# Slot-table filling moved to the third stage, and the second block's tiles in two runs

## The chip, the cores and the metric

The kernel runs on one core of one Trainium2 chip. The metric is device microseconds of one execution. The kernel before takes 806.78 us, the median of 3 runs (805.69 to 811.75). The profiled execution took 807.85 us by the same clock; the trace covers 806.1 us of it, from the first to the last instruction, and that is the time axis of every row below.

## The reference, cut to what matters

32 sequences of 256 tokens with 128 channels pass four layers, each added to its input:

```
x = x + L0_gnn(layernorm(x), adj)      # dense 256x256 adjacency of each sequence
x = x + L0_ffn(layernorm(x))           # 2 of 8 experts per SEQUENCE, 128 -> 256 -> 128, gelu
x = x + L1_gnn(layernorm(x), adj)      # the adjacency again, gate, elu
x = x + L1_ffn(layernorm(x))           # 2 of 8 experts per TOKEN, 128 -> 341 -> 128, silu(h1)*h3
# L1_ffn: top 2 of softmax(x @ router_w.T), renormalised gates; out = sum over both of gate * expert(x)
```

The change concerns the last layer. There each token goes to two experts, so the kernel gathers the tokens of one expert into tiles of 128 rows, runs each tile through its expert, and adds the two results of each token to its residual.

## The kernel before, in words

All data is float32. A token tile is 128 tokens; there are 64, two to a sequence. The 32 sequences are two blocks of 16 (`HB`).

**Stages.** First the first graph layer over all 32 sequences. Then, for each block in turn, the second stage (`ffn0`, the per-sequence experts; 16 ticks) and the third stage (`gnn1`, the second graph layer and the router's logits). The function `over_halves` lays both on one row of ticks; the second block's `ffn0` begins while the first block's `gnn1` ends. Last comes the fourth stage, `ffn1`: 142 tiles (`NG`), 71 (`NGB`) for each block, one tile per step of an unrolled loop, each engine working on a tile of its own age.

**Queues.** SP issues nearly every transfer, strictly in the written order, so a transfer that must wait holds all behind it. In the second stage it issues, for each sequence, four expert weight loads (`load_experts`: W1b L433, W2b L434, twice), each into one of four buffers that the sequence four earlier must have left; in the third stage one load of the transposed adjacency per sequence (`load_adjT`, L441, 256 KB), also four buffers deep. POOL issues the transfers with computed addresses: `dispatch` (L595) writes a token tile's rows to their slots in `slots_dram`, `give` (L640) writes an expert tile's results to `y_dram`.

**The slot table.** Each expert's tokens get consecutive slots, rounded up to whole tiles, so some of the 71 tiles of a block hold empty slots. `load_pad` (L445) fills all slots of a block with a row that marks "nothing" ahead of the dispatch, in four transfers per block (17, 18, 18 and 18 tiles; a tile is 66 KB). They stand among the expert loads of that block's second stage: after those of the seventh, ninth, eleventh and thirteenth sequence. POOL waits for the four landings (`d_pad`) before it dispatches.

**The routing.** The first block's routing runs on DVE (VectorE) between its other work from tick 43 on (`route_probs` to `table_steps`), and it already puts its tiles in two runs: the first 25 tiles (`FULL`) need only the first 16 token tiles, and hold no empty slot. The second block's routing runs inside the first 20 steps of the fourth stage (`second_route`), one piece a step; its end (`q_done`) lets POOL dispatch the second block's rows.

**The sums.** A sequence of the first block is summed during the tiles: from tile 94 (`GIVEN`) on, one sequence every three tiles, two loads of 128 KB from `y_dram` (`load_first_y`, L481), two adds on DVE (`first_sum`, L1344 and L1346) and a store (`store_sum`, L477), all through one set of buffers. The second block's 16 sequences are summed when all 142 tiles have been scattered, two sequences at a time (`load_y` L509 and L510, `last_sum` L1356 and L1358, `store` L849 on ACT's queue).

Of the kernel before, what the change touches and what calls it, by code (L numbers as in the profile page):

```python
# [22 lines left out]
P = 128  # L23
# [39 lines left out]
def build(nc, x, adj, W_rel, b_rel, W_root, g_gamma, g_beta, Wr, br, W1, b1, W2, b2, f_gamma, f_beta,  # L63
# [7 lines left out]
    T = S // P  # L71
# [12 lines left out]
    FULL = -(-(SUB * K * P - E * (P - 1)) // P)  # L84
    NG = BLOCKS * NGB
# [5 lines left out]
    with ctx:  # L91
# [145 lines left out]
        etmp_of = [h[:, SR * 3:SR * 3 + NGB * E].rearrange("p (g e) -> p g e", e=E) for h in b2half]  # L237
# [25 lines left out]
        full_upto = in_xp(E)  # L263
        cnt_i = in_xp(E).bitcast(mybir.dt.int32)
        ya = AJ[:].rearrange("p a t s -> p a (t s)")
        ybb = AT[:].rearrange("p a t s -> p a (t s)")
        z_y1, z_y2, z_sum = ya[:, 0, 0:2 * D], ybb[:, 0, 0:2 * D], ya[:, 1, 0:2 * D]
# [51 lines left out]
        o_in = [sem(f"o_in{i}") for i in range(4)]; o_b = sem("o_b"); o_out = [sem(f"o_out{i}") for i in range(4)]  # L319
        z_in = sem("z_in"); z_b = sem("z_b"); z_out = sem("z_out")  # L320
# [41 lines left out]
        PER_SUM = 3  # L362
        GIVEN = NG - PER_SUM * HB
# [5 lines left out]
        def _(sp):  # L369
# [104 lines left out]
            def store_sum(j):  # L474

                sp.wait_ge(z_b, j * 2 + 2)
                sp.dma_start(out[bass.ds(j, 1)].rearrange("b (p t) c -> p (b t) c", p=P), z_sum.rearrange("p (t c) -> p t c", c=D)).then_inc(z_out, 16)  # L477

            def load_first_y(j):
                for k, ybuf in enumerate((z_y1, z_y2)):  # L480
                    sp.dma_start(ybuf.rearrange("p (t c) -> p t c", c=D), y_dram[j * T * P + k * NT * P:(j + 1) * T * P + k * NT * P].rearrange("(p t) c -> p t c", p=P)).then_inc(z_in, 16)  # L481
            for n in range(NG):
# [6 lines left out]
                load_slots(n)  # L489
                if n >= GIVEN and (n - GIVEN) % PER_SUM == PER_SUM - 1:  # L490
                    j = (n - GIVEN) // PER_SUM
                    if j > 0:
                        store_sum(j - 1)
                    else:
                        for u in range(4):
                            sp.wait_ge(e_sc[u], 16 * len(range(u, NGB, 4)))
                    load_first_y(j)
            store_sum(NTB // 2 - 1)


            for u in range(4):
                sp.wait_ge(e_sc[u], 16 * len(range(u, NG, 4)))
            sp.wait_ge(z_out, 16 * (NTB // 2))

            def load_y(n, u):
                if live(n, 0, NTB // 4):
                    if not isinstance(n, int) or n >= 4:
                        sp.wait_ge(o_out[u], (n - u) * 4)
                    sp.dma_start(ya[:, u].rearrange("p (b t c) -> p b t c", t=T, c=D), y_dram[bass.ds(n * 4 * P + NTB * P, 4 * P)].rearrange("(b p t) c -> p b t c", p=P, t=T)).then_inc(o_in[u], 16)  # L509
                    sp.dma_start(ybb[:, u].rearrange("p (b t c) -> p b t c", t=T, c=D), y_dram[bass.ds(n * 4 * P + (NTB + NT) * P, 4 * P)].rearrange("(b p t) c -> p b t c", p=P, t=T)).then_inc(o_in[u], 16)  # L510
            pipeline(sp, NTB // 4, 0, load_y, peel=4)
# [143 lines left out]
        def _(act):  # L655
# [191 lines left out]
            def store(n, u):  # L847
                act.wait_ge(o_b, n * 2 + 2)
                act.dma_start(out[bass.ds(n * 2 + B // BLOCKS, 2)].rearrange("b (p t) c -> p b t c", p=P), ya[:, u].rearrange("p (b t c) -> p b t c", t=T, c=D)).then_inc(o_out[u], 16)  # L849
            pipeline(act, NTB // 4, 0, store, peel=4)  # L850
            for u in range(4):
                act.wait_ge(o_out[u], 16 * (NTB // 16))
            act.wait_ge(z_out, 16 * (NTB // 2))

        @block.vector
        def _(dve):
# [272 lines left out]
            def slots_split():  # L1129
                R = R_of[0]  # L1130
                qlink_(dve.tensor_tensor(R[5], R[0], R[5], ALU.add))
                qlink_(dve.tensor_tensor(R[1], R[5], ot(cnt[4]), ALU.is_lt))
                qlink_(dve.tensor_tensor(R[1], R[1], ot(cnt[3]), ALU.mult))
# [3 lines left out]
            def counts_first(b):  # L1137
                before(cnt[1], cnt[2], cnt[3])
                qlink_(dve.tensor_scalar(cnt[4], cnt[3], float(P), float(b * NGB * P), ALU.mult, ALU.add))

            def slots_all(b):
                R = R_of[b]
                qlink_(dve.tensor_tensor(R[5], R[5], ot(cnt[4]), ALU.add))
                qlink_(dve.tensor_tensor(R[5], R[0], R[5], ALU.add))
# [13 lines left out]
            def table_after(b):  # L1158
                qlink_(dve.tensor_tensor(etmp_of[b], oe(gidx[:], NGB), ot(cnt[2], NGB), ALU.is_ge))

            def table_expert(b):
                etab_b = etab[:, b * NGB:(b + 1) * NGB]
                qlink_(dve.tensor_reduce(etab_b, etmp_of[b], AX.X, ALU.add))
                qlink_(dve.tensor_scalar(etab_b, etab_b, float(E - 1), None, ALU.min))
# [89 lines left out]
            for t in range(TICKS):  # L1254
# [17 lines left out]
                if t == ROUTING + 5:  # L1272
                    slots_split()
# [10 lines left out]
            def second_route(n):  # L1284
# [20 lines left out]
                elif n == RANKS1 + 4:  # L1305
                    counts_first(1)
                elif n == RANKS1 + 5:
                    slots_all(1)
                elif n in (RANKS1 + 6, RANKS1 + 7):
                    slots_of(1, n - RANKS1 - 6)  # L1310
                elif n == RANKS1 + 8:
                    table_after(1)
                elif n == RANKS1 + 9:
                    table_expert(1)
                elif n == RANKS1 + 10:
                    table_steps(1)


            def ffn1(n, u):
# [15 lines left out]
                if live(n, N_XT, NG):  # L1335
# [3 lines left out]
                    dve.scalar_tensor_tensor(scatter_i[:, bass.ds(m, 1)], isk1[:, v], -float(NT * P), XS[:, v, D + 3:D + 4], ALU.mult, ALU.add).then_inc(e_gate, 1)  # L1339
            def first_sum(j):  # L1340
                dve.wait_ge(z_in, j * 32 + 32)
                if j > 0:
                    dve.wait_ge(z_out, j * 16)
                dve.tensor_tensor(z_sum, z_y1, z_y2, ALU.add).then_inc(z_b, 1)  # L1344
                dve.wait_ge(z_b, j * 2 + 1)
                dve.tensor_tensor(z_sum, z_sum, X[:, j * T:(j + 1) * T, :].rearrange("p t c -> p (t c)"), ALU.add).then_inc(z_b, 1)  # L1346
            for n in range(NG + N_SC):
                ffn1(n, n % UNROLL)
                second_route(n)
                if GIVEN <= n < NG and (n - GIVEN) % PER_SUM == PER_SUM - 2:  # L1350
                    first_sum((n - GIVEN) // PER_SUM)


            def last_sum(n, u):
                dve.wait_ge(o_in[u], (n - u) * 8 + 32)
# [282 lines left out]
```

## Time and profile before

| | |
|---|---|
| median of 3 runs | 806.78 us (805.69 to 811.75) |
| the profiled execution | 807.85 us; span of the trace 806.1 us |
| busy of that span | PE 686.9 us, DVE 524.2, ACT 487.3, POOL 541.4 |
| second stage, first block | about 143 to 214 us |
| second stage, second block | about 282 to 361 us |
| fourth stage, tiles | 451.0 to 779 us |
| closing sums | 781.2 us to the end |
| filling transfers | 8, of 1188 KB (six) and 1122 KB (two) |

PE is TensorE's matmuls, DVE VectorE, ACT ScalarE, POOL GpSimd; an SPq row is a transfer that SP issues. A row's time is from the span's start. Matmuls of one line that follow each other are merged into one row (x8, x16).

### The profile page before, as it was taken

The page shows a single profiled execution, that of the slowest core. Times are in us where ns is not written, and L with a number is a line of the kernel's source. Part 1 is how long each engine was busy: PE and PEld are TensorE (multiplying, and loading weights), DVE is VectorE, ACT ScalarE, POOL GpSimd, SP SyncE. Part 2 cuts the span into 40 slices and gives each one's busy share as a digit, 9 for nine tenths or more (in the row PEclk, how much of TensorE's full clock was granted, in tenths as well). Part 3 has the DMA queues.
Part 4 walks back from the last instruction along what each step waited for, and adds up shares of the span by engine and source line. Part 5 has one row for each costly group of instructions (what it writes and reads, how often), then busy time and mean ns, then how long its engine had stood idle before and what let it go on. Part 6 is the DMA issues. An engine that isn't in the chain of part 4 may idle for free.

```text
span 806.1 us, 18579 instructions
## 1 busy us (share of the span) xinstructions
PE 686.9 (85%) x4274; PEld 574.6 (71%) x4274; DVE 524.2 (65%) x2655; ACT 487.3 (60%) x1262; POOL 541.4 (67%) x789
## 2 busy tenths in 40 slices
PE   4899997978688897784787899999999999999950
PEld 3888895877556696672465688888888888888840
DVE  4777763265689939997798677444455556666624
ACT  2566676776567786755887455555555555555530
POOL 6999965465589754378666777777777777754430
PEclk9999997898889998996998699999999999999985
DMA  6986631499014539711221233232322224443328
GB/s 190 299 271 201 197 121 56 140 288 257 25 53 119 157 96 274 198 41 36 87 87 41 75 82 85 85 86 84 84 81 81 77 81 139 136 129 117 114 70 266
DMA packets 115461, 102.87 MB, mean 128 GB/s; under 512 B 13182, under 2 KB 97923, under 8 KB 115368
## 3 DMA queue, kind: packets, MB, share of 16 engines
q1 hardware_dynamic: 104520, 82.62, 36.6%
q0 software_dynamic: 8672, 17.08, 6.3%
q10 hardware_dynamic: 2176, 2.10, 0.7%
q8 instruction: 38, 0.62, 0.3%
q14 instruction: 55, 0.45, 0.2%
HBM read 62.51 MB, written 40.15 MB: 127 GB/s over the span
## 4 chain that ended last, share of the span: by engine, by line
PE 54%; DVE 14%; POOL 14%; issue 6%; DMA 4%; ACT 4%; SPq 3%; POOLq 0%; DVEq 0%; ACTq 0%
PE PS L1581 12%; PE PS L1605 10%; PE PS L1606 10%; PE PS L1597 6%; PE PS L1488 4%; POOL q L542 4%; POOL xx L555 3%; PE PS L1500 2%; PE PS L1558 2%; POOL rstd L560 2%; PE PS L1590 2%; DVE AJ L1217 2%; PE PS L1538 2%; DMA W2b<-in_L_ffn_W 2%; SPq L433 1%
## 5 line engine op out<-in xcount | busy, mean ns | idle before, releaser
L1325 DVE TENSOR_TENSOR xb<-PS,W2b 128x341 f32<-128x341 f32 x142 | 73.1, 515 | 125.3 <-ACT W2b L827 124.4
L595 POOL DMA_INDIRECT slots_dram<-rows_sb,slot_i x128 | 125.8, 983 | 35.9 <-issue 34.4
L1581 PEld LDWEIGHTS PS<-w2T,yb 128*128 128x128 f32 (+1 forms) x852 | 116.7, 190 | 29.4 <-issue 2.1
L827 ACT ACTIVATE W2b<-PS 128x341 f32<-128x341 f32 x142 | 64.9, 457 | 95.3 <-PE PS L1606 95.3
L1581 PE MATMUL PS<-w2T,yb 128*128 (+1 forms) x852 | 118.1, 274 | 1.4 <-ACT yb L841 1.4
L1605 PE MATMUL PS<-w1T,W2b 128*128 x284 | 106.2, 456 | 0.0
L1606 PE MATMUL PS<-w3T,W2b 128*128 x284 | 105.2, 452 | 0.0
L1488 PE MATMUL PS<-rows_sb,W1b 128*128 128x256 f32 x256 | 69.8, 422 | 7.4 <-DMA W2b<-in_L_ffn_W 7.4
L841 ACT ACTIVATE yb<-PS 128x384 f32<-128x384 f32 x142 | 69.7, 491 | 10.4 <-PE PS L1597 0.8
L1606 PEld LDWEIGHTS PS<-w3T,W2b 128*128 128x128 f32 x284 | 54.4, 192 | 27.9 <-issue 0.9
L756 ACT ACTIVATE gT<-PS,b1s 128x256 f32<-128x256 f32 x128 | 52.1, 473 | 31.4 <-PE PS L1488 31.2
L1500 PEld LDWEIGHTS PS<-W2b,gT 128*128 128x128 f32 x512 | 63.7, 197 | 10.3 <-issue 4.6
L1500 PE MATMUL PS<-W2b,gT 128*128 128x128 f32 x512 | 64.5, 281 | 7.1 <-DVE yb L999 7.0
L1597 PE MATMUL PS<-ident,xb 128*128 128x128 f32 x426 | 69.5, 272 | 0.0
L640 POOL DMA_INDIRECT y_dram<-gT,scatter_i x48 | 47.5, 989 | 28.9 <-ACT gT L835 17.6
L1488 PEld LDWEIGHTS PS<-rows_sb,W1b 128*128 128x128 f32 x256 | 52.4, 215 | 15.7 <-DMA W2b<-in_L_ffn_W 8.3
L640 POOL DMA_INDIRECT y_dram<-b2b,scatter_i x46 | 45.2, 984 | 26.9 <-ACT b2b L835 12.3
L640 POOL DMA_INDIRECT y_dram<-W1b,scatter_i x48 | 47.7, 994 | 15.9 <-issue 9.9
L618 POOL TENSOR_TENSOR rstd<-qc,minus_half 128x2 f32<-128x2 f32 (+1 forms) x48 | 40.9, 852 | 22.5 <-DVE nmc L1247 21.3
L1597 PEld LDWEIGHTS PS<-ident,xb 128*128 128x128 f32 x426 | 51.3, 141 | 0.1
L1558 PE MATMUL PS<-Wc,hT 128*128 128x384 f32 x128 | 51.3, 526 | 0.0
L581 POOL TENSOR_TENSOR xb<-xb,b2b 128x256 f32<-128x256 f32 x32 | 24.1, 754 | 40.5 <-ACT xb L750 34.6
(281 smaller groups left out, 1699.5 us busy)
## 6 DMA issues: line engine op xcount, KB each, us to landing
W2b<-slots_dram SPq DMA_DIRECT2D x142, 66.0 KB
AJ<-in_adj SPq DMA_DIRECT2D x32, 256.0 KB, 3.4
adjT_dram<-AT SPq DMA_DIRECT2D x32, 256.0 KB, 3.2
W1b<-in_L_ffn_W SPq DMA_DIRECT2D x64, 128.0 KB, 2.5
W2b<-in_L_ffn_W SPq DMA_DIRECT2D x64, 128.0 KB, 2.7
AT<-adjT_dram SPq DMA_DIRECT2D x32, 256.0 KB, 2.7
slots_dram<-pad_row SPq DMA_DIRECT2D x6, 1188.0 KB, 7.9
X<-in_x SPq DMA_DIRECT2D x32, 128.0 KB, 3.8
```

The source lines that it names most:

```text
L595: gp.indirect_dma_start(slots_dram, bass.IndirectOffsetOnAxis(ap=slot_i[:, j, k:k + 1].bitcast(mybir.dt.uint32), axis=0), rows_sb[:, j], N ...
L640: gp.indirect_dma_start(y_dram, bass.IndirectOffsetOnAxis(ap=scatter_i[:, m:m + 1].bitcast(mybir.dt.uint32), axis=0), YS[m % RING], None, ...
L827: act.activation(sg[:, v % 2], ps[1 + v % 2][:, 0:H], ACT.Silu).then_inc(e_silu, 1)
L841: act.activation(hhT[:, v % 2].rearrange("p c s -> p (c s)"), ps[5][:, 0:HC * P], ACT.Copy).then_inc(e_hT, 1)
L1325: dve.tensor_tensor(hh[:, v % 2, 0:H], ps[3 + v % 2][:, 0:H], sg[:, v % 2], ALU.mult).then_inc(e_hh, 1)
L1488: last = pe.matmul(ps[2 + n % 2 * K + k][:, c * S:(c + 1) * S], W1b[:, n % 4, k, c * P:(c + 1) * P], X0T[:, n * S:(n + 1) * S], start=True ...
L1500: last = pe.matmul(ps[(1, 6)[m % 2]][:, at:at + D], gT[:, m % 2, k, c, t * P:(t + 1) * P], W2b[:, m % 4, k, c], start=(c == 0), stop=(c == ...
L1558: last = pe.matmul(pp[:, t, 0:3 * D], turned[:, at % 2, t * P:(t + 1) * P], Wc[:].rearrange("p a c -> p (a c)"), start=True, stop=True)
L1581: last = pe.matmul(ps[6 + v % 2][:, 0:D], hhT[0:h, v % 2, c], w2T[0:h, bass.ds(e_of_y, 1), c].rearrange("p o d -> p (o d)"), start=(c == 0 ...
L1597: last = pe.transpose(ps[5][:, c * P:(c + 1) * P], hh[:, v % 2, c * P:(c + 1) * P], ident[:])
L1605: pe.matmul(ps[1 + v % 2][:, 0:H], xsT[:, v % 2], w1T[:, bass.ds(e_of_h, 1)].rearrange("p o h -> p (o h)"), start=True, stop=True)
L1606: pe.matmul(ps[3 + v % 2][:, 0:H], xsT[:, v % 2], w3T[:, bass.ds(e_of_h, 1)].rearrange("p o h -> p (o h)"), start=True, stop=True).then_in ...
```

## The change: what it does

**Filling.** The first block's filling leaves out the first 25 tiles, which are full: 46 tiles in transfers of 11, 12, 11 and 12. The second block's still covers 71. The four transfers of a block move from among the expert loads to among the adjacency loads of the same block's third stage.

**Two runs in the second block.** The second block's tiles are ordered so that those needed for its first 20 token tiles (10 sequences) come first; at most 47 tiles (`EARLY_TILES`). Its routing has more small steps and ends, as far as the slots go, three tiles later. The table of experts compares 71 tiles with 16 limits in place of 8.

**Sums.** 26 sequences are summed during the tiles, the first block's every two tiles from tile 96, ten of the second block's every one and a half tiles from tile 129 (`GIVEN2`), when 71 + 47 tiles have been scattered. They go through two sets of buffers, and SP issues the loads ahead of the older store. Six sequences (`LATE`) are left for the end: one at a time, twelve loads of 128 KB, written out with no loop.

```diff
+    LATE = 6
+    EARLY = NTB - LATE * T
+    EARLY_TILES = (EARLY * K * P + E * (P - 1)) // P
+    SUMS = B - LATE
...
-        PER_SUM = 3
-        GIVEN = NG - PER_SUM * HB
+        GIVEN = 96
+        GIVEN2 = 129
+        SUM_AT = [GIVEN + 2 * j for j in range(HB)] + [GIVEN2 + 3 * i // 2 for i in range(SUMS - HB)]
...
             def load_pad(block, part):
-                first, end = (block * NGB + NGB * i // 4 for i in (part, part + 1))
+                from_ = FULL if block == 0 else 0
+                first, end = (block * NGB + from_ + (NGB - from_) * i // 4 for i in (part, part + 1))
...
                     load_experts(n)
-                    if n >= base + 6 and n % 2 == 0 and n < base + 14:
-                        load_pad(half, (n - base - 6) // 2)
...
                     load_adjT(n)
+                    if n % 2 == 1 and n < base + 12:
+                        load_pad(half, (n - base - 5) // 2)
...
             def load_first_y(j):
+                if j >= 2:
+                    sp.wait_ge(z_b, j * 2 - 3)
...
-            for n in range(NG):
+            for n in range(SUM_AT[-1] + 1):
...
-                load_slots(n)
-                if n >= GIVEN and (n - GIVEN) % PER_SUM == PER_SUM - 1:
...
+                if n < NG:
+                    load_slots(n)
+                if n == SUM_AT[0]:
+                    scattered(NGB)
+                if n == SUM_AT[HB]:
+                    scattered(NGB + EARLY_TILES)
+                if n in SUM_AT:
+                    j = SUM_AT.index(n)
                     load_first_y(j)
-            store_sum(NTB // 2 - 1)
+                    if j >= 2:
+                        store_sum(j - 2)
+            store_sum(SUMS - 2)
+            store_sum(SUMS - 1)
...
+            scattered(NG)
+            for i in range(LATE):
+                j = SUMS + i
+                for k, ybuf in enumerate((ya, ybb)):
+                    sp.dma_start(ybuf[:, i * T * D:(i + 1) * T * D].rearrange("p (t c) -> p t c", c=D), y_dram[j * T * P + k * NT * P:(j + 1) * T * P + k * NT * P].rearrange("(p t) c -> p t c", p=P)).then_inc(o_in[i], 16)
...
+            def counts_early():
+                whole_tiles(at_tile(1, EARLY - 1), True, cnt[4])
+                before(cnt[4], full_upto, cnt[3])
+
+            def counts_late():
+                qlink_(dve.tensor_tensor(cnt[1], cnt[1], cnt[4], ALU.subtract))
+                before(cnt[1], cnt[2], cnt[0])
+                qlink_(dve.tensor_tensor(cnt[0], cnt[0], cnt[4], ALU.subtract))
+                qlink_(dve.tensor_scalar(cnt[0], cnt[0], full_all, None, ALU.add))
...
                 elif n == RANKS1 + 4:
-                    counts_first(1)
+                    counts_early()
                 elif n == RANKS1 + 5:
-                    slots_all(1)
-                elif n in (RANKS1 + 6, RANKS1 + 7):
-                    slots_of(1, n - RANKS1 - 6)
+                    counts_late()
+                elif n == RANKS1 + 6:
+                    counts_offsets()
+                elif n == RANKS1 + 7:
+                    slots_ranks(1)
                 elif n == RANKS1 + 8:
-                    table_after(1)
-                elif n == RANKS1 + 9:
+                    slots_shift(1)
+                elif n in (RANKS1 + 9, RANKS1 + 10):
+                    slots_of(1, n - RANKS1 - 9)
+                elif n == RANKS1 + 12:
+                    table_after()
+                elif n == RANKS1 + 13:
                     table_expert(1)
```

On SP's queue in the first block's second stage, a filling transfer stood between two sequences' weight loads (before; `pad_row` is the marking row, `eidx` the experts of a sequence):

```order
L434 DMA W2b<-in_L_ffn_W 128x2x128
L445 DMA slots_dram<-pad_row 128x17x132
L431 TENSOR_LOAD eidx
L431 ISA x2
L433 ISA
L433 DMA W1b<-in_L_ffn_W 128x256
```

Now the weight loads of that stage follow each other, and the filling stands between adjacency loads of the third stage:

```order
L441 DMA W1b<-in_L_ffn_W 128x256
L442 DMA W2b<-in_L_ffn_W 128x2x128
L449 DMA AT<-adjT_dram 128x512 x2
L454 DMA slots_dram<-pad_row 128x11x132
L449 DMA AT<-adjT_dram 128x512 x2
L454 DMA slots_dram<-pad_row 128x12x132
```

On SP's queue at the end of the tiles (`W2b` from `slots_dram` is an expert tile's input; `AJ`, `AT` and `b2b` are the buffers of the sums), before:

```order
L472 DMA W2b<-slots_dram 128x132 x3
L477 DMA out<-AJ 128x256
L481 DMA AJ<-y_dram 128x256
L481 DMA AT<-y_dram 128x256
L477 DMA out<-AJ 128x256
L509 DMA AJ<-y_dram 128x2x256
L510 DMA AT<-y_dram 128x2x256
```

and now, where the last two rows come six times in place of eight, each half the size:

```order
L481 DMA W2b<-slots_dram 128x132 x2
L492 DMA b2b<-y_dram 128x256 x2
L486 DMA out<-b2b 128x256
L492 DMA b2b<-y_dram 128x256 x2
L486 DMA out<-b2b 128x256 x3
L522 DMA AJ<-y_dram 128x256
L522 DMA AT<-y_dram 128x256
```

The loads of a sum now stand ahead of a store, and the closing loads follow three stores.

## Rows read from the trace of the kernel before

**Rows 1.** The page, part 4: share of the longest chain, by line.
```profile
PE PS L1581 12%; PE PS L1605 10%; PE PS L1606 10%; PE PS L1597 6%; PE PS L1488 4%; POOL q L542 4%; POOL xx L555 3%; PE PS L1500 2%; PE PS L1558 2%; POOL rstd L560 2%; PE PS L1590 2%; DVE AJ L1217 2%; PE PS L1538 2%; DMA W2b<-in_L_ffn_W 2%; SPq L433 1%
```

**Rows 2.** Windows: length, busy (x count), granted clock, share of DMA engines, GB/s.
```profile
183.00:200.00 17.00, 14.83 (x94) 13.66 (x92) 9.86 (x43) 12.72 (x32) 9.13 (x14) 0.90 1.10 265
```

**Rows 3.** Timeline of PE, second stage, first block: start, length, work [idle before].
```profile
151.06 1.89 PE L1488 MATMUL PS<-rows_sb,W1b 128*128 128x256 f32 x8
...
154.58 1.89 PE L1488 MATMUL PS<-rows_sb,W1b 128*128 128x256 f32 x8
...
165.73 1.89 PE L1488 MATMUL PS<-rows_sb,W1b 128*128 128x256 f32 x8
...
181.82 2.89 PE L1488 MATMUL PS<-rows_sb,W1b 128*128 128x256 f32 x8 [3.16 <-DMA W2b<-in_L_ffn_W]
...
199.97 3.60 PE L1488 MATMUL PS<-rows_sb,W1b 128*128 128x256 f32 x8 [2.17 <-DMA W2b<-in_L_ffn_W]
...
208.70 1.89 PE L1488 MATMUL PS<-rows_sb,W1b 128*128 128x256 f32 x8
```

**Rows 4.** Timeline of SP's issues, same stage.
```profile
166.81 1.78 SPq L441 DMA_DIRECT2D AT<-adjT_dram  x4
...
171.79 0.46 SPq L445 DMA_DIRECT2D slots_dram<-pad_row  x1
...
191.63 3.18 SPq L433 DMA_DIRECT2D W1b<-in_L_ffn_W  x1
```

**Rows 5.** Windows: second block's second stage; its third stage.
```profile
309.00:349.00 40.00, 28.57 (x158) 24.78 (x157) 37.33 (x140) 24.01 (x61) 17.11 (x26) 0.87 0.79 204
...
380.00:412.00 32.00, 24.90 (x136) 18.17 (x135) 24.84 (x143) 26.57 (x78) 20.97 (x27) 0.95 0.31 90
```

**Rows 6.** Timeline of SP, third stage, second block.
```profile
389.57 0.33 SPq L441 DMA_DIRECT2D AT<-adjT_dram  x1
```

**Rows 7.** Timeline of PE, there.
```profile
403.12 1.13 PE L1538 MATMUL PS<-hrel,AT 128*128 128x128 f32 x8 [1.06 <-DVE AJ L1217]
```

**Rows 8.** The page, part 6: a transfer's issues, KB each, us to landing.
```profile
slots_dram<-pad_row SPq DMA_DIRECT2D x6, 1188.0 KB, 7.9
```

**Rows 9.** Timeline, one tile with a sum near the end of the fourth stage.
```profile
764.87 0.52 DVE L1325 TENSOR_TENSOR xb<-PS,W2b 128x341 f32<-128x341 f32 x1 [1.10 <-ACT W2b L827]
...
766.34 0.43 DVE L1344 TENSOR_TENSOR AJ<-AJ,AT 128x256 f32<-128x256 f32 x1 [0.31 <-DMA AT<-y_dram]
...
767.14 0.51 DVE L1325 TENSOR_TENSOR xb<-PS,W2b 128x341 f32<-128x341 f32 x1
...
767.22 0.49 PE L1597 MATMUL PS<-ident,xb 128*128 128x128 f32 x3
```

**Rows 10.** Timeline of DVE, the second block's routing among the tiles.
```profile
480.08 0.17 DVE L1139 TENSOR_SCALAR xp<-xp 128x8 f32<-128x8 f32 x1
...
487.46 0.06 DVE L1152 MEMSET hold<- 1x3 f32 x1
```

**Rows 11.** Timeline of POOL, the first dispatch of the second block.
```profile
492.42 0.96 POOL L595 DMA_INDIRECT slots_dram<-rows_sb,slot_i  x1 [0.30 <-issue]
```

**Rows 12.** Timeline, the first sum of the first block.
```profile
662.58 0.43 SPq L481 DMA_DIRECT2D AT<-y_dram  x1
...
664.75 0.43 DVE L1344 TENSOR_TENSOR AJ<-AJ,AT 128x256 f32<-128x256 f32 x1 [0.22 <-DMA AT<-y_dram]
```

**Rows 13.** Window of the fourth stage in which sums run.
```profile
664.00:770.00 106.00, 106.00 (x659) 87.67 (x658) 65.17 (x268) 61.83 (x141) 63.31 (x64) 1.00 0.42 125
```

**Rows 14.** Timeline, closing sums: first load, eighth load, fourth sum, last add.
```profile
781.24 0.37 SPq L509 DMA_DIRECT2D AJ<-y_dram  x1
...
784.73 0.47 SPq L510 DMA_DIRECT2D AT<-y_dram  x1
...
791.32 0.69 DVE L1356 TENSOR_TENSOR AT<-AT,AJ 128x512 f32<-128x512 f32 x1
...
802.66 0.69 DVE L1358 TENSOR_TENSOR AJ<-AT,X 128x512 f32<-128x512 f32 x1
```

More of the change, by code:

```diff
@@ L262, in build @@
         cnt = [in_xp(E) for _ in range(6)]
-        full_upto = in_xp(E)
+        upto = in_xp(2 * E)
+        full_upto, rest_upto = upto[:, 0:E], upto[:, E:2 * E]
+        full_all = upto[:, E - 1:E]
+        seen = in_xp(NGB)
         cnt_i = in_xp(E).bitcast(mybir.dt.int32)
-        ya = AJ[:].rearrange("p a t s -> p a (t s)")
-        ybb = AT[:].rearrange("p a t s -> p a (t s)")
-        z_y1, z_y2, z_sum = ya[:, 0, 0:2 * D], ybb[:, 0, 0:2 * D], ya[:, 1, 0:2 * D]
+        ya, ybb = (t[:].rearrange("p a t s -> p (a t s)") for t in (AJ, AT))
+        of_z = [b2half[1][:, i * T * D:(i + 1) * T * D] for i in range(6)]
+        z_y, z_sum = [of_z[0:2], of_z[2:4]], of_z[4:6]
         def tokens(t, m):
@@ L476, in store_sum, with scattered @@
                 sp.wait_ge(z_b, j * 2 + 2)
[L477 removed]
+                sp.dma_start(out[j:j + 1].rearrange("b (p t) c -> p (b t) c", p=P), z_sum[j % 2].rearrange("p (t c) -> p t c", c=D)).then_inc(z_out[j % 2], 16)
             def load_first_y(j):
[L480 to L482 removed]
+                if j >= 2:
+                    sp.wait_ge(z_b, j * 2 - 3)
+                for k, ybuf in enumerate(z_y[j % 2]):
+                    sp.dma_start(ybuf.rearrange("p (t c) -> p t c", c=D), y_dram[j * T * P + k * NT * P:(j + 1) * T * P + k * NT * P].rearrange("(p t) c -> p t c", p=P)).then_inc(z_in[j % 2], 16)
+            def scattered(tiles):
+                for u in range(4):
+                    sp.wait_ge(e_sc[u], 16 * len(range(u, tiles, 4)))
+            for n in range(SUM_AT[-1] + 1):
                 if n == 0:
@@ L844, in _ @@
                 ffn1(n, n % UNROLL)
[L847 to L853, printed above, removed]
+            for i in range(LATE):
+                j = SUMS + i
+                act.wait_ge(o_b, i * 2 + 2)
+                act.dma_start(out[j:j + 1].rearrange("b (p t) c -> p (b t) c", p=P), ya[:, i * T * D:(i + 1) * T * D].rearrange("p (t c) -> p t c", c=D)).then_inc(o_out, 16)
+            act.wait_ge(o_out, 16 * LATE)
+            for u in range(2):
+                act.wait_ge(z_out[u], 16 * (SUMS // 2))
         @block.vector
@@ L1135, in slots_split @@
                 qlink_(dve.tensor_tensor(R[5], R[5], R[1], ALU.add))
[L1137 to L1144, printed above, removed]
             def slots_of(b, k):
@@ L1349, in _ @@
                 second_route(n)
[L1350 to L1355, printed above, removed]
-                dve.tensor_tensor(ybb[:, u], ybb[:, u], ya[:, u], ALU.add).then_inc(o_b, 1)
-                dve.wait_ge(o_b, n * 2 + 1)
-                dve.tensor_tensor(ya[:, u], ybb[:, u], X[:, bass.ds(n * 4 + NTB, 4), :].rearrange("p t c -> p (t c)"), ALU.add).then_inc(o_b, 1)
-            pipeline(dve, NTB // 4, 0, last_sum, peel=4)
+                if n + 1 in SUM_AT:
+                    first_sum(SUM_AT.index(n + 1))
+            for i in range(LATE):
+                part = slice(i * T * D, (i + 1) * T * D)
+                dve.wait_ge(o_in[i], 32)
+                dve.tensor_tensor(ybb[:, part], ybb[:, part], ya[:, part], ALU.add).then_inc(o_b, 1)
+                dve.wait_ge(o_b, i * 2 + 1)
+                dve.tensor_tensor(ya[:, part], ybb[:, part], tokens_of(SUMS + i), ALU.add).then_inc(o_b, 1)
         @block.tensor
```

58 lines of the change are left out of this document (28 added, 30 removed).

## The prediction, made before the changed kernel ran

> **What bounds the kernel now.** I read the chain of waits first [rows 1]. Its largest entries are the matmuls of the fourth stage (L1581, L1605, L1606, L1597): in the tiles PE is the bound, and nothing that the change adds to other engines there costs time while PE waits for none of it. Two entries are of another kind: expert weights that land late (DMA W2b, 2% of the span) and SP's issuing of them (L433, 1%). They belong to the first block's second stage, so I read that stage next, window by window and then PE's and SP's timelines.
>
> There the DMA engines are full: share 1.10 between 183 and 200 us [rows 2]. An undisturbed tick of PE takes 154.58 - 151.06 = 3.52 us, but from 165.73 to 208.70 us nine ticks took 42.97 us, 4.77 each [rows 3]. In that stretch PE sat idle for 3.16 and 2.17 us for weights, and after each of these pauses it ran slower: 2.89 and 3.60 us for eight matmuls in place of 1.89, with a granted clock of 0.90 in the window [rows 2, 3]. SP's timeline has the cause: after a filling transfer the next weight load's issue itself took 3.18 us, where four adjacency loads were issued in 1.78 [rows 4]. The weights wait behind the filling.
>
> Last the end: from the first closing load at 781.24 us to 806.1 us PE has nothing to do [rows 14].
>
> **The filling leaves the first block's second stage.** Lost there: 42.97 - 9 x 3.52 = 11.3 us. Not all of it comes back: four adjacency loads of 256 KB still stand on SP ahead of the ninth sequence's weights [rows 4], and two tick pauses with a broadcast load of biases stay. I leave 1.1 us for these. Gain 10.2 us. Bounds: at least the two named pauses with their slow bursts, 3.16 + 2.17 + 1.00 + 1.71 = 8.0 us, less one slow burst if PE's clock falls anyway, 6.3; at most 11.3.
>
> **The filling leaves the second block's second stage.** Its transfers filled the engines there too (share 0.79), but DVE was busy 37.33 of the 40 us and PE only 28.57 [rows 5]: the first block's routing sets the pace. Gain 0, at most 1.5 us.
>
> **The filling enters the third stages.** Its cover is the depth of the adjacency buffers: the load issued at 389.57 us feeds the matmuls at 403.12, four ticks and 13.5 us later [rows 6, 7], and these waited for DVE, not for it. A filling transfer of 1188 KB landed in 7.9 us on a crowded queue [rows 8]; at the 265 GB/s of rows 2 it needs 4.6 us. In the second block four of them, 18 to 32 us, enter a stretch of 32 us whose engines were busy 0.31 of it, 10 us [rows 5]. Between nothing and a backlog of 10 us, and both are under 13.5. SP itself is held 3 us at a time, and behind it stand only these loads. In the first block the transfers are 726 and 792 KB, and the cover is the same. Cost 0; if the cover fails, see the third rival. POOL needs the landings only when it dispatches, well after.
>
> **The longer routing of the second block.** Sixteen steps of 8 elements (0.17 us each, 0.2 with the link between them) stand where three were, five of 256 elements (0.43 by the sum's add of that shape) where two were, a comparison of 1136 elements where 568 were [rows 9, 10]. The fullest tile now gets the reduction of those 1136, at most 4.4 x 0.43 = 1.9 us, and three small steps: 2.5 us. In an undisturbed tile DVE idles 1.10 us, and its product, ended at 765.39, is wanted by PE at 767.22: 1.83 us of slack [rows 9]. Together 2.9 us. Cost 0.
>
> **POOL starts the second block later.** The slots are ready (487.46 us) three tiles later; with a tile of 767.14 - 764.87 = 2.27 us that is about 494.3, where POOL was dispatching from 492.42 on [rows 10, 11]. POOL goes from one issue to the next there, 0.30 us apart, so it carries the delay along until it has caught up; the first sum's loads then come 2 us later. DVE, which waited 0.22 us for them [rows 12], then waits 2.2, against a slack of 1.83. Cost 0.4 us, no less than 0, at most 2.
>
> **More sums among the tiles.** A sum takes DVE 0.87 us (two adds), under its 1.10 of idle time in every tile [rows 9], and there is at most one to a tile. The loads came 2.2 us after issue [rows 12]; they are now issued before the store, and two sets of buffers let the store land late. The DMA engines go from a share of 0.42 [rows 13] to an estimated 0.55, from the bytes. Cost 0.
>
> **The end.** Twelve loads of 128 KB in place of sixteen of 256 KB. SP's pace is (784.73 - 781.24) / 7 = 0.50 us, so the twelfth is issued at 786.7, and with 2.2 us to landing [rows 12] its data are there at 788.9. By bytes: eight old loads had landed by 791.32, 10.1 us after the start; twelve new ones have three quarters of their bytes, 7.6 us, so 788.8, with stores between up to 790. I take 789.4. Two adds make it 790.3, and from the last add's end (803.35) to the end of the span it was 2.75 us; with half the store, 2.5. End 792.8 where it was 806.1: gain 13.3 us, between 12.0 and 14.0.
>
> By the Trainium skill, DMA: Bandwidth & Descriptors, section Bandwidth (Measured), transfers should be batched to 1 MiB or more; its fit of 2.0 us and the bytes at 436 GB/s gives an estimated 2.3 us to 128 KB and 2.6 to 256, so that halving a transfer saves little if each is paid singly. The trace has eight loads landed 10.1 us after the first issue, where the fit would add up to 21 us.
>
> **Sum.** 10.2 + 13.3 - 0.4 = 23.1 us. The profiled execution took 807.85 us, 1.75 more than its span and 1.07 above the median; it would come to 784.7, and the median of 806.78 to **783.7 us**.
>
> **Rivals.**
> First, the weights remain late without the filling (adjacency and bias loads alone fill the queue, or ACT cannot keep 3.52 us a tick): against it, PE ran ticks of 3.52 us from 151 us on, ahead of the fillings, with the same weights [rows 3]. Then about 2 of the 10.2 us come: 792. Chance 0.08.
> Second, the second block's second stage gains too, since DVE was not busy all the time [rows 5]: 1.5 to 3 us more, 781. Chance 0.06.
> Third, the adjacency loads fall behind by more than 13.5 us and PE waits in the third stage, say 1.5 us for each of three transfers: 788. Chance 0.05.
> Fourth, **slower**: the sums fall behind. DVE takes them in order, so a load that lands w late holds the tiles' products. Over two tiles DVE has 2.2 us to spare and a sum takes 0.87, so it loses from w = 1.3 on; over one and a half, 1.65 and from 0.8. If loads took 5.0 us (the fourth closing sum came 6.6 us after its last load's issue [rows 14]), w = 2.8 and 16 x 1.5 + 10 x 2.0 = 44 us are lost: 828. It is slower by over 1% from a landing of 4.4 us or so. Against it, the share of 0.42 and loads of 2.2 us in that stage [rows 12, 13]. Chance 0.03.
> Fifth, the closing loads do not overlap: twelve of 2.2 us make the end 811, 5 us later than before, and with the second stage's gain 802. That is what paying each transfer singly comes to. Rows 14 speak against it. Chance 0.01.
> Sixth, the change does not do what it says: the second run's first tiles are not all scattered when SP asks for it at tile 129, SP holds the tiles' inputs, and half of the closing gain goes: 790. Chance 0.03.
>
> **Chances and range.** The forecast, 780 to 787, has 0.74. About 1% (8 us) is what a measurement of this kernel can tell from no change. Faster by over 1%: forecast, first, second, third and sixth rival, less 0.02 for a larger shortfall: 0.94. Within: fifth and those 0.02, 0.03. Slower: 0.03. From the low bounds (6.3 + 12.0 - 2 = 16.3) I get 790.5, from the high ones (11.3 + 1.5 + 14.0 = 26.8) 780. Range 780 to 790.
>
> **What would show it.** In the profile after: ticks of about 3.5 us through the first block's second stage, and W2b gone from the longest chain; the filling's rows in the third stages, and PE's L1538 matmuls still waiting for DVE; tiles of 2.26 us up to the last; the closing loads starting about 10 us earlier than 781.2, and 11.6 us from there to the end. A pause of PE for AT, a tile over 2.3 us where sums run, or a last load landed over 9 us after the first would each prove a step wrong.

## The result, and the profile after

The changed kernel takes **787.02 us** (median of 4 runs, 786.38 to 789.25), where the kernel before takes 806.41 (median of 4, 805.69 to 811.75): a ratio of 0.9751, 95% interval 0.9724 to 0.9777, or 18 to 22 us less. The forecast was 783.7, with a range of 780 to 790: the sum had 23.1 us, and 19.4 came, at the edge of the 780 to 787 that had most of the chance. The profiled execution is the slowest of the four, 789.25 us with a span of 787.5, and the rows of this section are from it. A time in them stands beside that of another kernel only as a distance within each trace, since the first stage, in which nothing is changed, ends up to 4.5 us apart from one execution to the next (the second stage's first matmul begins between 141.2 and 145.7 us in the 14 traces).

**First block's second stage.** The largest entries of the longest chain, from the page of after, no longer hold the weights' W2b or SP's issuing of them, both of which stood in [rows 1]:

```profile
PE PS L1615 11%; PE PS L1639 10%; PE PS L1640 10%; PE PS L1631 6%; PE PS L1522 4%; PE PS L1534 4%; POOL q L553 3%; POOL xx L566 3%; PE PS L1592 3%; POOL rstd L571 2%; PE PS L1624 2%; PE PS L1572 2%; DVE AJ L1242 2%; POOL slots_dram L606 1%; DVE X L1277 1%
```

The timeline of PE, after, in that stage (the columns of [rows 3]):

```profile
163.72 1.89 PE L1522 MATMUL PS<-rows_sb,W1b 128*128 128x256 f32 x8
...
171.71 1.99 PE L1522 MATMUL PS<-rows_sb,W1b 128*128 128x256 f32 x8 [0.80 <-DMA W2b<-in_L_ffn_W]
...
196.41 1.89 PE L1522 MATMUL PS<-rows_sb,W1b 128*128 128x256 f32 x8
```

The same nine ticks take 196.41 - 163.72 = 32.7 us where they took 42.97 [rows 3]: 10.3 us back. One pause of 0.80 us is left, at the sequence behind the four adjacency loads. The window of [rows 2], after, with windows of the third stage and of the sums:

```profile
183.00:200.00 17.00, 17.00 (x119) 16.05 (x118) 12.50 (x60) 15.22 (x39) 12.57 (x19) 1.00 0.36 105
...
380.00:412.00 32.00, 26.30 (x152) 19.27 (x150) 27.97 (x168) 27.14 (x80) 19.90 (x26) 0.98 0.84 208
664.00:770.00 106.00, 105.28 (x654) 87.14 (x654) 69.97 (x275) 61.19 (x140) 61.87 (x63) 1.00 0.53 155
```

The transfer engines' share fell from 1.10 to 0.36 in the first, and PE is busy throughout. In the third stage it rose from 0.31 [rows 5] to 0.84. Among the sums it is 0.53, where I had estimated 0.55.

**Third stage of the second block.** SP's filling, and PE's matmuls on the adjacency:

```profile
390.55 0.44 SPq L454 DMA_DIRECT2D slots_dram<-pad_row  x1
394.09 3.87 SPq L449 DMA_DIRECT2D AT<-adjT_dram  x2
```
```profile
400.83 1.13 PE L1572 MATMUL PS<-hrel,AT 128*128 128x128 f32 x8 [1.05 <-DVE AJ L1242]
...
408.80 1.13 PE L1572 MATMUL PS<-hrel,AT 128*128 128x128 f32 x8 [1.12 <-DVE AJ L1242]
```

SP is held for 3.87 us over two adjacency loads behind a filling, and PE still waits for DVE, as in [rows 7], never for AT.

**The first sum.** Here is the loss. POOL, at the second block's first dispatch:

```profile
485.67 0.96 POOL L606 DMA_INDIRECT slots_dram<-rows_sb,slot_i  x1 [2.59 <-DVE hold L1174]
486.93 0.96 POOL L606 DMA_INDIRECT slots_dram<-rows_sb,slot_i  x1 [0.30 <-issue]
488.19 2.11 POOL L606 DMA_INDIRECT slots_dram<-rows_sb,slot_i  x1 [0.30 <-issue]
490.61 0.96 POOL L606 DMA_INDIRECT slots_dram<-rows_sb,slot_i  x1 [0.31 <-issue]
```

It waits 2.59 us for the slots, in place of 0.30 [rows 11], and then one dispatch takes 2.11 us, not 0.96. It catches neither up until the first block's last scatter (the 71st on L651), which now starts 4.8 us after the 91st tile's product on DVE:

```profile
649.50 0.52 DVE L1357 TENSOR_TENSOR xb<-PS,W2b 128x341 f32<-128x341 f32 x1 [1.10 <-ACT W2b L838]
...
654.25 0.98 POOL L651 DMA_INDIRECT y_dram<-gT,scatter_i  x1 [0.30 <-issue]
```

Before the change it was 1.1 us:

```profile
658.86 0.52 DVE L1325 TENSOR_TENSOR xb<-PS,W2b 128x341 f32<-128x341 f32 x1 [1.10 <-ACT W2b L827]
...
659.96 0.98 POOL L640 DMA_INDIRECT y_dram<-gT,scatter_i  x1 [0.30 <-DMA y_dram<-gT,scatter_i]
```

SP waits for that scatter; its queue, DVE and PE after the change:

```profile
656.48 0.80 SPq L492 DMA_DIRECT2D b2b<-y_dram  x2
```
```profile
659.04 0.42 DVE L1379 TENSOR_TENSOR b2b<-b2b 128x256 f32<-128x256 f32 x1 [3.87 <-DMA b2b<-y_dram]
```
```profile
657.26 0.74 PE L1640 MATMUL PS<-w3T,W2b 128*128 x2
...
660.69 0.30 PE L1624 MATMUL PS<-ident,W2b 128*128 128x128 f32 x1 [2.03 <-DVE W2b L1363]
...
662.12 1.34 PE L1640 MATMUL PS<-w3T,W2b 128*128 x2
```

DVE stands 3.87 us in front of the first add, the tiles' products behind it; PE then stands 2.03 us, and after that runs its matmuls in 1.34 us where they took 0.74. The window shows the granted clock there:

```profile
661.00:665.00 4.00, 4.00 (x16) 3.14 (x15) 2.35 (x9) 1.16 (x3) 3.09 (x4) 0.57 0.50 151
```

0.57 is close to the lower of the two levels (1.2 of 2.4 GHz). Ten tiles there (91st to 101st) take 26.5 us where they took 22.6: 3.9 us lost.

**The end.** First and last closing load, last sum:

```profile
775.78 0.33 SPq L522 DMA_DIRECT2D AJ<-y_dram  x1
...
780.94 0.43 SPq L522 DMA_DIRECT2D AT<-y_dram  x1
...
784.47 0.42 DVE L1391 TENSOR_TENSOR AT<-AT,AJ 128x256 f32<-128x256 f32 x1 [0.17 <-DMA AT<-y_dram]
784.93 0.42 DVE L1393 TENSOR_TENSOR AJ<-AT,X 128x256 f32<-128x256 f32 x1
```

From the first closing load to the end of the span it is 11.7 us, where it was 24.9 [rows 14]. SP issues one every 0.47 us, and the last landed 8.7 us after the first was issued.

### The profile page after: what moved, and what is told of

It is laid out like the page before. It is cut to its first block, busy times and chain, and to the rows that moved or that the text cites. A ratio compares the mean times of both kernels' runs of the same rounds, so it can differ in the third digit from the quotient of the medians.

```text
span 787.5 us, 18638 instructions
## 1 busy us (share of the span) xinstructions
PE 688.1 (87%) x4274; PEld 576.3 (73%) x4274; DVE 530.5 (67%) x2689; ACT 487.3 (62%) x1262; POOL 544.3 (69%) x789
## 4 chain that ended last, share of the span: by engine, by line
PE 56%; DVE 15%; POOL 14%; issue 6%; ACT 4%; DMA 3%; SPq 2%; POOLq 0%; DVEq 0%; ACTq 0%
PE PS L1615 11%; PE PS L1639 10%; PE PS L1640 10%; PE PS L1631 6%; PE PS L1522 4%; PE PS L1534 4%; POOL q L553 3%; POOL xx L566 3%; PE PS L1592 3%; POOL rstd L571 2%; PE PS L1624 2%; PE PS L1572 2%; DVE AJ L1242 2%; POOL slots_dram L606 1%; DVE X L1277 1%
## 5 line engine op out<-in xcount | busy, mean ns | idle before, releaser
L651 POOL DMA_INDIRECT y_dram<-gT,scatter_i x48 | 47.9, 997 | 28.7 <-ACT gT L846 19.0
L1522 PE MATMUL PS<-rows_sb,W1b 128*128 128x256 f32 x256 | 66.6, 408 | 0.8 <-DMA W2b<-in_L_ffn_W 0.8
L651 POOL DMA_INDIRECT y_dram<-b2b,scatter_i x46 | 45.7, 994 | 26.5 <-ACT b2b L846 12.0
L651 POOL DMA_INDIRECT y_dram<-W1b,scatter_i x48 | 47.7, 993 | 15.7 <-issue 9.5
L1522 PEld LDWEIGHTS PS<-rows_sb,W1b 128*128 128x128 f32 x256 | 50.5, 207 | 7.5 <-DMA W2b<-in_L_ffn_W 1.0
L1592 PE MATMUL PS<-Wc,hT 128*128 128x384 f32 x128 | 53.4, 544 | 0.0
L1572 PE MATMUL PS<-hrel,AT 128*128 128x128 f32 x256 | 36.7, 288 | 14.4 <-DVE AJ L1242 13.0
```

Of the source, the lines that this page charges most:

```text
L651: gp.indirect_dma_start(y_dram, bass.IndirectOffsetOnAxis(ap=scatter_i[:, m:m + 1].bitcast(mybir.dt.uint32), axis=0), YS[m % RING], None, ...
L1522: last = pe.matmul(ps[2 + n % 2 * K + k][:, c * S:(c + 1) * S], W1b[:, n % 4, k, c * P:(c + 1) * P], X0T[:, n * S:(n + 1) * S], start=True ...
L1592: last = pe.matmul(pp[:, t, 0:3 * D], turned[:, at % 2, t * P:(t + 1) * P], Wc[:].rearrange("p a c -> p (a c)"), start=True, stop=True)
```

## The experiments

Distances within a trace, in us: nine ticks of the first block's second stage; from the first tile's product on DVE to the 91st (90 tiles); from there to the 101st; how long after the 91st the first block's last scatter starts; DVE's wait for the first sum's loads and PE's pause after it; from the last scatter's start to the end. The time is the median.

| kernel | time | 9 ticks | 90 tiles | 10 tiles | scatter | DVE waits | PE pauses | end |
|---|---|---|---|---|---|---|---|---|
| before | 806.41 | 43.0 | 203.4 | 22.6 | 1.1 | 0.22 | 0 | 27.0 |
| after | 787.02 | 32.7 | 203.4 | 26.5 | 4.8 | 3.87 | 2.03 | 13.9 |
| filling alone | 797.34 | 32.8 | 203.4 | 22.6 | 1.3 | 0.39 | 0 | 26.5 |
| sums alone | 795.50 | 43.3 | 203.4 | 23.7 | 3.6 | 2.74 | 0.89 | 14.3 |
| sums three tiles later | 784.70 | 32.6 | 204.4 | 22.6 | 3.6 | 0 | 0 | 13.8 |
| second filling back | 787.83 | 32.1 | 204.4 | 23.8 | 3.7 | 2.90 | 1.06 | 14.5 |
| first filling back | 790.24 | 36.3 | 203.4 | 26.8 | 5.1 | 4.11 | 2.30 | 14.3 |
| after, again | 787.60 | 33.1 | 204.4 | 23.9 | 3.6 | 2.95 | 1.11 | 14.2 |
| slots two tiles earlier | 786.89 | 32.4 | 205.4 | 22.6 | 1.1 | 0.64 | 0 | 14.0 |
| closing on two queues | 785.43 | 32.1 | 203.4 | 22.6 | 3.5 | 0 | 0 | 13.5 |
| later sums, again | 784.14 | 33.2 | 203.5 | 22.6 | 3.5 | 0 | 0 | 13.9 |
| after, a third time | 788.03 | 32.6 | 204.3 | 23.5 | 3.5 | 2.57 | 0.73 | 14.1 |
| two queues, again | 785.05 | 32.8 | 203.4 | 22.6 | 3.6 | 0 | 0 | 13.2 |

**Filling alone**: the kernel before, with the change's place and size of the filling.

```diff
-                first, end = (block * NGB + NGB * i // 4 for i in (part, part + 1))
+                from_ = FULL if block == 0 else 0
+                first, end = (block * NGB + from_ + (NGB - from_) * i // 4 for i in (part, part + 1))
...
                     load_adjT(n)
+                    if n % 2 == 1 and n < base + 12:
+                        load_pad(half, (n - base - 5) // 2)
```

> The kernel before with the filling's new size and place alone (46 and 71 tiles, in the third stages); sums and routing as before. My theory: the first block's second stage gets back about 10 us, of which some 9.4 are left where the tiles begin, and nothing after that changes: 806.4 - 9.4 = 797 us (796 to 798.5). Rival, that part of these microseconds comes from the other edits or is given back by waits for the adjacency in the third stage: 800 us or more.

797.34 us, ratio 0.9876 [0.9847, 0.9904]: 10.0 us less by the ratio, and the nine ticks are 10.2 shorter. That term stands by itself.

**Sums alone**: the change, with the filling as before.

> The changed kernel with the filling as before (71 tiles a block, among the expert loads); two runs in the second block, 26 sums among the tiles, six at the end. My theory: the closing gives 13.2 us, the first sum's wait takes 4.0, so 806.4 - 9.2 = 797 us (796 to 799), and a pause of PE of some 4 us stands at tile 96 or 97. Rival, that the pause there comes from the earlier start of the tiles or from the filling's place: no pause, 793 us.

795.50 us, ratio 0.9846 [0.9799, 0.9893]: 12.4 us less by the ratio; the end is 12.8 us shorter, and 1.1 are lost at the first sum. I had expected the 4 us of the profile of after there. The pause comes without the filling's new place, and is smaller in this execution.

**Sums three tiles later**: the change, with the sums later against the tiles, so that the last scatter is done before SP asks.

```diff
-            GIVEN = 96
-            GIVEN2 = 129
+            GIVEN = 99
+            GIVEN2 = 130
```

> The changed kernel with the sums of the first block from tile 99 on in place of 96, still every two tiles, and the ten of the second block from tile 130 in place of 129. My theory: the pause at the first sum is SP waiting for the first block's last scatter, which POOL now finishes 3.7 us later relative to the tiles; 5.5 us of waiting on SP are covered by three tiles of 2.26 us, the pause goes and 4 us come back: 787.0 - 4 = 783 us (782 to 784.5). Rival, that sums every two tiles, with their loads ahead of the store, crowd DVE or the queue whenever they begin: the pause moves with the first sum to tile 99 and the time stays at 786 to 787 us.

784.70 us, ratio 0.9721 [0.9698, 0.9744]. The first sum waits for nothing, and the ten tiles take 22.6 us as before the change, although the last scatter starts 3.6 us after the 91st tile there too. The first sum, on DVE, with the add behind the tile's work and no idle time ahead of it (from a second run of this kernel):

```profile
656.11 0.84 SPq L492 DMA_DIRECT2D b2b<-y_dram  x2
```
```profile
658.93 0.52 DVE L1357 TENSOR_TENSOR xb<-PS,W2b 128x341 f32<-128x341 f32 x1 [1.05 <-ACT W2b L838]
...
660.00 0.42 DVE L1379 TENSOR_TENSOR b2b<-b2b 128x256 f32<-128x256 f32 x1
...
661.18 0.52 DVE L1357 TENSOR_TENSOR xb<-PS,W2b 128x341 f32<-128x341 f32 x1 [0.31 <-ACT W2b L838]
```

**Second block's filling back** among its expert loads, the first block's left in the third stage.

> The changed kernel with the second block's filling (71 tiles) back among the expert loads of its second stage; the first block's stays in the third stage with 46 tiles. My theory: in that stage DVE's routing sets the pace, so nothing changes: 787 us (786 to 788). Rival, that a part of the gain came from the second block too: 789 us or more. Third, that the second block's filling costs something where it now stands: 786 us or less.

787.83 us, ratio 0.9766 [0.9738, 0.9795], as the change itself. Where the second block's filling stands makes no difference that shows, in its second stage or its third.

**First block's filling back** among its expert loads, with the change's size of 46 tiles.

> The changed kernel with the first block's filling, still 46 tiles, back among the expert loads of the second stage; the second block's stays in the third stage. My theory: what counts is that the weights wait behind it, so the size matters in proportion: 46 of 71 tiles take 0.65 of the 11 us lost before, about 7, so 7 minus the 1 us that stays anyway are lost again, and the time is 787 + 6 = 793 us (791 to 795). Rival, that the 25 tiles left out made most of the gain, since four shorter transfers land before the weights are wanted: 787 to 789 us.

790.24 us, ratio 0.9805 [0.9783, 0.9828]. The nine ticks take 36.3 us: 3.65 lost against the change, where 10.3 are lost with 71 tiles. PE's pauses there:

```profile
175.38 1.99 PE L1524 MATMUL PS<-rows_sb,W1b 128*128 128x256 f32 x8 [1.97 <-DMA W2b<-in_L_ffn_W]
...
180.89 1.99 PE L1524 MATMUL PS<-rows_sb,W1b 128*128 128x256 f32 x8 [1.73 <-DMA W2b<-in_L_ffn_W]
```

Two thirds of the tiles cost one third of the time: pauses of 1.97 and 1.73 us were followed by bursts of 1.99, where 3.16 and 2.17 before had bursts of 2.89 and 3.60 behind them [rows 3]. So by these traces the smaller size brought about 6.6 of the 10.3 us, and the place the other 3.65. My estimate in proportion to the tiles was too large. The times bear this out less sharply: 790.24 us is 2.6 above the change beside it (787.60, next), and the intervals overlap.

**The change, again**, beside the next two.

> The changed kernel once more, on the chip of the two runs beside it. Theory: 785 to 789 us, with a pause of PE at tile 96 whose size differs between executions with POOL's lateness (1 to 4 us). Rival, that the pause is fixed: 4 us each time.

787.60 us (782.77 to 791.21, 6 runs), ratio 0.9779 [0.9747, 0.9812]. Its profile has no long dispatch, and its ten tiles take 23.9 us, 1.3 more than before the change: the loss at the first sum differs from one execution to the next.

**Slots ready two tiles earlier**: the second block's steps on DVE packed closer, the sums left where the change has them.

```diff
                 elif n == RANKS1 + 5:
                     counts_late()
-                elif n == RANKS1 + 6:
                     counts_offsets()
-                elif n == RANKS1 + 7:
+                elif n == RANKS1 + 6:
                     slots_ranks(1)
-                elif n == RANKS1 + 8:
                     slots_shift(1)
-                elif n in (RANKS1 + 9, RANKS1 + 10):
-                    slots_of(1, n - RANKS1 - 9)
+                elif n in (RANKS1 + 7, RANKS1 + 8):
+                    slots_of(1, n - RANKS1 - 7)
```

> The changed kernel with the second block's routing in fewer steps: late counts and offsets in one tile, ranks and shift in one tile, so the slots are ready one tile later than before the change in place of three; sums from tile 96 as in the change. My theory: POOL finds the slots ready when it comes to them, its lateness of 2.5 to 3.7 us goes, so does the pause at tile 96, and the time falls by 1 to 4 us against the changed kernel beside it, although the sums start where they did; DVE's fuller tiles cost nothing as long as its slack of 1.83 us holds. Rival, that the early and dense sums make the pause: no change against the changed kernel. Second rival, that the fuller tiles of routing make PE wait: a tile of over 2.6 us near tile 14 or 15 and the time up to 2 us longer.

POOL waited only 0.59 us for the slots, the last scatter came 1.1 us after the 91st tile as before the change, and the ten tiles took 22.6 us. So the loss goes when POOL is on time as well as when the sums are later: it is POOL's lateness, and not the denser sums. POOL is on time here against the tiles, and in part because they are slower. Its first dispatch began 37.8 us behind the first tile's product (37.0 before, 39.5 after), and one dispatch beside the compare took 2.09 us. But the 90 tiles took 2.0 us longer than before the change: the 15 that hold the denser steps 35.1 us for 33.7, with a pause of PE of 0.95, as the second rival had it, and the first seven, ahead of them, 0.6 more. The time, 786.89 us, is no better than the change's 787.60 beside it.

**Closing loads on two queues**: sums three tiles later, and of the twelve closing loads six issued by SP and six by ACT.

> The changed kernel with the sums from tiles 99 and 130 (as in the run with the sums three tiles later), and at the end the six second loads of a sequence issued by ACT's queue in place of SP's, so that each queue issues six. My theory: SP's issue pace of 0.47 us for each of twelve loads sets the closing, the last load is issued 2.5 us earlier, and the closing shortens by 1 to 2 us, to 782 to 783 us. Rival, that the bytes set it (2.4 MB at some 280 GB/s): no change, 784 us.

785.43 us, ratio 0.9753 [0.9734, 0.9772]. Twelve loads were issued in 2.8 us in place of 5.6, and the end took 13.5 us in place of 13.8 (13.2 for 13.9 in the second pair of traces, below). My theory, that the pace of SP's issues sets the end, fell. What the earlier issue gained was mostly lost again until landing: the last load landed 5.7 us after its own issue, where it took 3.4 with SP alone. The Trainium skill, DMA: Bandwidth & Descriptors, section Issuing engines are not separate DMA queues, says that transfers of several issuers share the same engines and that a second issuer saves only the time of issuing; the traces agree, with 2.8 us of issuing saved, and 0.3 and 0.7 us of the end.

**The better version, again**, beside the change and two queues, on one chip.

> The kernel of the change with its sums three tiles later (from tile 99, and from 130), a second time, beside the kernel of the change on the same chip. Theory (the first sum's loads wait for the first block's last scatter, and PE's pause for it costs 1 to 4 us): 1 to 4 us less than the kernel of the change beside it, and tiles 90 to 100 in 22.5 us. Rival (the 2 to 3 us between the two in earlier runs were scatter): within 1 us of it.

> The kernel of the change unaltered, for comparison on this chip: 785 to 790 us, tiles 90 to 100 in 23.6 to 26.5 us, the first sum's loads waiting for the first block's last scatter.

> Sums three tiles later and the twelve closing loads issued by SP and by ACT, six each, a second time. Theory (bytes and landing set the end, not the pace of issues): within 1 us of the kernel with later sums alone. Rival (issue pace counts): 2 us or more less than it.

Later sums: 784.14 us (783.46 to 784.90, 5 runs), ratio 0.9707 [0.9680, 0.9733]. The change: 788.03 us (784.70 to 789.82, 6 runs), 0.9743 [0.9714, 0.9772]. Two queues: 785.05 us, 0.9709 [0.9681, 0.9736]. Moving the sums by three tiles brings 3.9 us in this comparison; the intervals of the ratios still overlap a little. In the profiles of these runs the change lost 1.0 us at the first sum (DVE waited 2.57 us, PE 0.73, with the granted clock at 1.00 behind it) and later sums none. The rest of the 3.9 is not accounted for by these two traces, which differ also in PE's clock in earlier stages that the two kernels have in common. Two queues are no faster than later sums alone (785.05 against 784.14 us).

**The long dispatch**: the change, in which DVE's compare of 1136 elements and its reduction of as many each run five times in a row.

```diff
                 elif n == RANKS1 + 12:
-                    table_after()
+                    for _ in range(5):
+                        table_after()
...
-                qlink_(dve.tensor_reduce(etab_b, etmp_of[b], AX.X, ALU.add))
+                for _ in range(5 if b == 1 else 1):
+                    qlink_(dve.tensor_reduce(etab_b, etmp_of[b], AX.X, ALU.add))
```

> The kernel of the change, in which DVE's compare of 1136 elements (two inputs in SBUF) and its reduction of 1136 elements (one input) each run five times in a row, 6.8 us each; the copies write the same values again. In three of the runs so far a POOL dispatch took 2.1 us, and in each of these it began 0.05 to 0.08 us after the compare had; where it began 0.12 us or more ahead of the compare it took 0.96, and beside the reduction it always did. Theory (a dispatch that begins while DVE's two-input compare runs must wait until that has ended): one to five dispatches beside the five compares take 1.5 us or more, none beside the five reductions does, those stay at 0.95 to 1.1. Rival (the three were a coincidence, or the dispatch waits for any long DVE work): all stay near 1.0 beside the compares too, or the reductions lengthen them as well. Time: 10.9 us more DVE work among the tiles, of which some is idle time, so 790 to 798 us.

798.27 us, one run, just above the 790 to 798 expected. DVE's five compares and five reductions, and POOL beside them:

```profile
488.42 6.84 DVE L1181 TENSOR_TENSOR b2b<-gidx,xp 128x1136 f32<-128x1136 f32 x5
...
496.37 6.81 DVE L1186 TENSOR_REDUCE etab<-b2b 128x71 f32<-128x1136 f32 x5
```
```profile
488.47 2.12 POOL L606 DMA_INDIRECT slots_dram<-rows_sb,slot_i  x1 [0.30 <-issue]
490.90 1.06 POOL L606 DMA_INDIRECT slots_dram<-rows_sb,slot_i  x1 [0.31 <-issue]
492.27 1.11 POOL L651 DMA_INDIRECT y_dram<-W1b,scatter_i  x1 [0.30 <-issue]
...
497.65 0.96 POOL L606 DMA_INDIRECT slots_dram<-rows_sb,slot_i  x1 [0.30 <-issue]
```

The dispatch that began 0.05 us after the first compare took 2.12 us. The four transfers behind it each began about 0.2 us ahead of the end of a compare (one every 6.84 / 5 = 1.37 us), took 1.04 to 1.11, and all five ended 0.83 to 0.87 us after the end of the compare in which they began. Beside the reductions none took over 1.00. So POOL's indirect transfer waits out a compare that has begun before it, and the rival falls. The compare has two inputs and the reduction one, but the compare also writes 1136 elements where the reduction writes 71; these runs do not separate the two.

## Why the prediction was right, and where its sum was short

**Filling out of the first block's second stage: right.** 10.2 forecast, 10.3 in the trace, 10.0 by the kernel with the filling alone. First rival (weights late without it): one pause of 0.80 us, no more.

**Filling out of the second block's, and into the third stages: right.** Its place there makes no difference (787.83 against 787.02), so the second rival, a gain from it, falls; PE never waited for AT, so the third does.

**The longer routing: right.** 0 forecast. The 15 tiles from the 11th product to the 26th hold all its new steps, and took 33.7 us before the change and 33.7 in each of ten traces with it. Its fullest tile took 3.4 us from one product to the next; the two behind it, of 2.0 and 1.2, made that up, and PE did not pause. That the 90 tiles take about 203.4 us in some executions and about 204.4 in others has another place: the first seven, ahead of the new steps, took 15.9 to 16.0 us in the former, with a granted clock of 0.98 or 0.99 in their first 10 us, and 16.8 to 16.9 in the latter, with 0.88 to 0.90.

**POOL's lateness at the first sum: the step that was mis-sized.** It was forecast at 0.4 us, at most 2, and cost 3.9 in the profile of after, 1.0 to 1.3 in four others with the same sums and routing, and 4.2 in a fifth. The mechanism was right, and so was the slack: PE's pause is DVE's wait less 1.80 to 1.85 us in all six traces that have both, where I had read 1.83 from [rows 9]. Three things were missing. POOL's lateness at the last scatter is 2.4 to 2.6 us in the four (3.5 to 3.7 after the 91st tile, 1.1 before the change), not 2.0, so DVE waits 2.6 to 3.0 and not 2.2. In the profile of after and in that with the first filling back, a dispatch that met DVE's compare added 1.15 more. And after these two pauses, of 2.03 and 2.30 us, PE's clock was lowered and cost 1.9 us again; the sum had no term for this, although [rows 3] shows it. Of the signs that were to prove a step wrong, this step brought one: a tile of 5.8 us where the sums begin. Without the loss, with the sums three tiles later, the kernel takes 784.70 and 784.14 us, within 1.4 of the sum without its 0.4.

**More sums among the tiles: right.** Once the first sum's loads are in time, the ten tiles take 22.6 us. Fourth rival: the sums did not fall behind; some of the later ones made a tile of 2.4 to 2.9 us, and the next tiles made it up. Sixth rival: from the 101st tile to the 142nd it takes 92.4 us both before and after, so what SP waits for at tile 129 cost the tiles nothing.

**The end: right.** 11.7 us where 11.6 were forecast, 13.1 gained where 13.3 were; the last load landed 8.7 us after the first was issued, under the 9 that were to prove it wrong. Of the two reasons given with it, SP's pace counts for 0.3 to 0.7 us only; the other, the bytes, fits the transfer engines' share of 0.90 from 780 to 784 us. The fifth rival, loads paid singly, would have taken 12 x 2.2 = 26 us.

The profiled pair adds up: 9.3 us gained up to the first tile's product, 3.9 lost among the 142 tiles, 13.2 gained behind the last product; 18.6 in all, as the spans (806.1 and 787.5). But the 9.3 are near the forecast 10.2 partly by chance. They are 2.0 by which this execution came to the nine ticks earlier, the 10.3 of the ticks, and 3.0 lost between them and the tiles, for which no step had a term. That stretch took 249.7 us there, at a mean granted clock of 0.86, and 246.8 before the change; in the other traces it took 245.5 to 248.3, so the loss belongs to this execution and not to the change. With it and the first sum's loss, the closing loads began 5.5 us earlier than before, and not the 10 that were to show the forecast.

## What to carry to other kernels

When work is made later on an engine that has no idle time to catch up, follow its delay to the point where someone waits for that engine's last piece, and compare it there with the slack; here a wait that passed the slack by 2 us cost another 1.9 in PE's clock. The whole loss went when the consumer merely started three tiles later. The large transfers among small ones that PE needs soon cost more than in proportion to their size (10.3 us for 71 tiles, 3.65 for 46); among the adjacency loads, four buffers ahead of their use, they cost nothing that shows.

## What the runs showed of the hardware that was not expected

**A long two-input compare on DVE holds up POOL's indirect transfers.** In 12 traces of kernels with the 1136-element compare (1.33 us), the four dispatches that began 0.05 to 0.08 us after it did took 2.09 to 2.12 us; the eight that began 0.12 to 0.19 us ahead of it took 0.95 or 0.96. Beside the reduction of as many elements, one input, it was 1.00 at most. The Trainium skill, SBUF — State Buffer, section Who interferes with whom, says that a DVE instruction with two inputs in SBUF contends with a GpSimd instruction that reads SBUF, that the order of issue decides which of the two blocks, and that a reduction on trn2 never contends. The traces agree that the compare holds a dispatch that begins after it and the reduction none; where the dispatch began first, the compare took its 1.33 us all the same. The section also reports a probe in which `tensor_tensor` did not stall a DMA; here the compare, a `tensor_tensor`, did stall an indirect one, and the measurement decides.

**A pause can cost twice.** At the first sum, pauses of PE of 0.73 to 1.11 us (four traces) cost 0.2 us beyond themselves, and those of 2.03 and 2.30 us cost 1.9 beyond, with a lower clock behind them (0.57 in the 4 us behind each). In the second stage, with the first filling back, pauses of 1.97 and 1.73 us left the granted clock at 1.00 from 165 to 200 us. Between 1.11 and 2.03 us the runs have no other case at the first sum.
